# C's rows in a ring of six, and five B rows for GpSimd's drives in the two middle batches

**Profiler page.** One profiled execution on the slowest core, in us unless ns is written; L12 is line 12 of the kernel. 1 busy time (PEld: TensorE's weight loads), 2 busy tenths in 40 slices (PEclk: granted clock), 3 DMA queues, 4 the chain that ended last, 5 costly groups with the idle time before them and its releaser, 6 DMA issues.

```text
span 2003.5 us, 25091 instructions
## 1 busy us (share of the span) xinstructions
PE 1794.9 (90%) x9090; PEld 1172.4 (59%) x9090; DVE 1720.6 (86%) x1332; ACT 1336.0 (67%) x1926; POOL 1642.7 (82%) x508
## 2 busy tenths in 40 slices
PE   8778888887789899898899899899899999998999
PEld 3346666665555555555555555565677777765554
DVE  3699999999899999998899999998899999994111
ACT  3486667666577777766677777766877777773332
POOL 0298999987999999999999999999899999996100
PEclk9898999889789999999899999999999999999999
DMA  4655665686686677697776777697777777776100
GB/s 155 220 200 204 205 210 204 211 305 246 234 296 207 239 243 248 215 330 267 259 220 221 245 236 240 213 335 249 221 240 240 241 241 241 241 251 221 51 32 32
DMA packets 121691, 446.17 MB, mean 223 GB/s; under 512 B 10592, under 2 KB 43616, under 8 KB 88800
## 3 DMA queue, kind: packets, MB, share of 16 engines
q1 hardware_dynamic: 114800, 419.93, 59.8%
q0 software_dynamic: 6768, 24.64, 6.3%
HBM read 381.62 MB, written 62.91 MB: 222 GB/s over the span
## 4 chain that ended last, share of the span: by engine, by line
PE 39%; DVE 27%; issue 14%; POOL 12%; ACT 5%; DMA 3%; DVEq 0%; SPq 0%; POOLq 0%; ACTq 0%
DVE state L1323 16%; PE bank_a L665 10%; POOL prod L1461 9%; PE y_ps L606 9%; DVE row L1305 7%; PE row L600 3%; PE bank_b L665 3%; DVE conv L1297 3%; PE row L687 3%; PE row L563 2%; PE bank_b L520 2%; POOL drive_rows L1453 2%; DMA yy_d<-yy 2%; ACT decay L1018 2%; PE bank_a L676 1%
## 5 line engine op out<-in xcount | busy, mean ns | idle before, releaser
L1461 POOL TENSOR_TENSOR prod<-state,c_rows 128x2048 f32<-128x2048 f32 x256 | 1168.6, 4571 | 121.9 <-DVE state L1323 71.5
L1323 DVE TENSOR_TENSOR_SCAN state<-decay,row 128x1024 f32<-128x1024 f32 x365 | 830.3, 2283 | 23.0 <-POOL prod L1461 7.8
L606 PEld LDWEIGHTS y_ps<-ident,prod 128*128 128x128 f32 x4096 | 488.3, 146 | 293.8 <-issue 153.7
L606 PE MATMUL y_ps<-ident,prod 128*128 128x128 f32 x4096 | 559.1, 283 | 89.0 <-POOL prod L1461 88.7
L1018 ACT ACTIVATE decay<-delta,a 128x1024 f32<-128x1024 f32 x365 | 411.6, 1140 | 54.0 <-DVE state L1323 53.4
L1305 DVE TENSOR_TENSOR row<-du,row 128x1024 f32<-128x1024 f32 x301 | 364.3, 1210 | 28.2 <-PE row L563 28.0
L665 PE MATMUL bank_a<-w_o,xnT 128*128 128x512 f32 x816 | 380.8, 596 | 7.0 <-ACT sums L1085 7.0
L1453 POOL TENSOR_TENSOR drive_rows<-du,b_rows 128x1024 f32<-128x1024 f32 x147 | 355.3, 2417 | 6.9 <-DMA b_rows<-bc_d 6.9
L1323 DVE TENSOR_TENSOR_SCAN state<-row,drive_rows 128x1024 f32<-128x1024 f32 x147 | 334.1, 2272 | 11.4 <-POOL prod L1461 7.9
L1018 ACT ACTIVATE row<-delta,a 128x1024 f32<-128x1024 f32 x147 | 164.2, 1117 | 205.4 <-DVE state L1323 205.3
L563 PE MATMUL row<-parts,sel 96*128 96x512 bf16 x602 | 188.0, 394 | 70.1 <-DVE state L1323 63.8
(11 more groups left out here) (162 smaller groups left out, 1913.5 us busy)
## 6 DMA issues: line engine op xcount, KB each, us to landing
c_rows<-bc_d SPq DMA_DIRECT2D x256, 1024.0 KB, 5.8
xrow<-in_x SPq DMA_DIRECT2D x32, 512.0 KB, 8.2
skip<-u_d SPq DMA_DIRECT2D x32, 512.0 KB, 8.1
yy_d<-yy SPq DMA_DIRECT2D x32, 512.0 KB, 9.8
u_d<-conv SPq DMA_DIRECT2D x24, 512.0 KB, 7.5
ctx<-u_d SPq DMA_DIRECT2D x48, 256.0 KB, 6.8
x<-in_x SPq DMA_DIRECT2D x24, 512.0 KB, 10.6
x<-yy_d POOLq DMA_DIRECT2D x24, 512.0 KB, 9.6
```

The source lines that it names most:

```text
L606: last = nc.tensor.matmul(y_ps[:, i * P:(i + 1) * P], source[:, i * P:(i + 1) * P], ident[:, :], start=(first and i % (H // P) == 0), stop ...
L1323: nc.vector.tensor_tensor_scan(state[:, q % STATES, :], factor, term, 0.0, ALU.mult, ALU.add).then_inc(scan_done, 1)
L1461: nc.gpsimd.tensor_tensor(prod[:, i:i + 2, :], state[:, i:i + 2, :], c_rows[:, i:i + 2, :], ALU.mult).then_inc(prod_ready, 1)
```

**Old kernel.**

| | us |
|---|---|
| median of three runs | 2007.42 |
| profiled execution: its own time | 2005.32 |
| profiled execution: span | 2003.5 |
| TensorE busy | 1794.9 (90%) |
| VectorE busy | 1720.6 (86%) |
| GpSimd busy | 1642.7 (82%) |
| ScalarE busy | 1336.0 (67%) |
| DMA c_rows<-bc_d, issue to landing, median | 5.8 |

**Computes.**

```python
x_dbl = einsum('ke,bel->bkl', x_proj_w, u)     # dt_lo (32 rows), Bm (16 rows), Cm (16 rows)
delta = softplus(einsum('er,brl->bel', dt_proj_w, dt_lo) + dt_proj_b)
def step(state, (d_t, B_t, C_t, u_t)):
    state = state * exp(d_t[..., None] * A) + (d_t * u_t)[..., None] * B_t[:, None, :]
    y_t = einsum('ben,bn->be', state, C_t)
y = (scan of step + D * u) * silu(z)           # z = layernorm(x)
x = x + y
x = x + ffn(layernorm(x))                      # 1024 x 1024 weight, plus top 2 of 8 rank-8 experts
```

**Patch.** The ring c_rows has six places in place of four, and each pair of C rows is issued for one pair of steps further on. In the second and third batch, GpSimd makes the drives of rows 1, 3, 8, 11 and 14 in every block; before, it made those of 1, 3, 6, 8, 11 and 14 in blocks 0 to 5 of a batch and of 1, 3, 6, 11 and 14 in blocks 6 and 7. Block 0 of the first batch goes from six rows to five as well. Row steps that leave GpSimd's list go to TensorE's spread and VectorE's drive. To hold it in SBUF, b_rows has five places in place of six, parts has one copy in place of two (a new batch's parts are first made in conv and moved by one ScalarE instruction a batch), bT lies in other tiles, and the places of some tiles of the end are different.

```diff
-RING, DECAYS, STATES, PRODS, DRIVES = 4, 3, 4, 4, 2
+RING, DECAYS, STATES, PRODS, DRIVES = 6, 3, 4, 4, 2
+FROM_PARTS = 3
-B_ROWS = (1, 3, 6, 8, 11, 14)
+KEPT = 5
+B_ROWS = [(1, 3, 6, 11, 14), (1, 3, 8, 11, 14), (1, 3, 8, 11, 14), (1, 3, 6, 11, 14)]
-ON_POOL = [... if ON_PE[E] else tuple(n for n in B_ROWS if n != 8 or len(HALVES[E]) > 1) for E in range(NBLK)]
+ON_POOL = [... if ON_PE[E] else B_ROWS[E // NE] for E in range(NBLK)]
...
-        parts = sb("parts", [96, 2, L], BF16)
+        parts = sb("parts", [96, L], BF16)
+        new_parts = conv[0:96, 0, :].bitcast(BF16)[:, 0:L]
-        bT = sb("bT", [P, NE, 2 * DS])
-        b_rows = sb("b_rows", [P, len(B_ROWS), L])
+        b_rows = sb("b_rows", [P, KEPT, L])
...
                 if m % 2 and E * DS + m > 1:
-                    load_c((E * DS + m + 1) // 2)
+                    load_c((E * DS + m + RING - 3) // 2)
...
+                source = new_parts if E and E % NE == 0 and n < FROM_PARTS else parts
+                if E and E % NE == 0 and n >= FROM_PARTS:
+                    pe.wait_ge(parts_moved, E // NE)
                 after(pe, scan_done, q - 1)
                 for h in range(2):
-                    last = nc.tensor.matmul(row[n % 2][:, half(h)], sel[...], parts[:, E // NE % 2, half(h)], start=True, stop=True)
+                    last = nc.tensor.matmul(row[n % 2][:, half(h)], sel[...], source[:, half(h)], start=True, stop=True)
...
+            def move_parts(b):
+                act.wait_ge(split_done, b)
+                act.wait_ge(b_ready, R_BEFORE[b * NE])
+                nc.scalar.activation(parts[:, :], new_parts[:, :], ACT.Copy).then_inc(parts_moved, 1)
...
             def section(E, m):
+                if b and r == 0 and m == 0:
+                    move_parts(b)
```

More of the change, by code:

```diff
@@ L104 @@
 POOL_ROWS = {0: (1, 6, 11, 14), B - 1: (1, 6, 14)}
-ON_POOL = [(1, 14) if E == NE - 1 else (1, 6, 14) if E == NE - 2 else POOL_ROWS[E // NE] if ON_PE[E] else tuple(n for n in B_ROWS if n != 8 or len(HALVES[E]) > 1) for E in range(NBLK)]
+ON_POOL = [(1, 14) if E == NE - 1 else (1, 6, 14) if E == NE - 2 else POOL_ROWS[E // NE] if ON_PE[E] else B_ROWS[E // NE] for E in range(NBLK)]
 P_STEPS = [(E, n) for E in range(NBLK) for n in ON_POOL[E]]
@@ L160, in program @@
         xd = sb("xd", [P, L])
-        parts = sb("parts", [96, 2, L], BF16)
+        parts = sb("parts", [96, L], BF16)
+        new_parts = conv[0:96, 0, :].bitcast(BF16)[:, 0:L]
         xrow = sb("xrow", [P, L])
-        gsum, gmean, gsq, glnvar, grstd, gbias = (sb(n, [P, 1]) for n in ("gsum", "gmean", "gsq", "glnvar", "grstd", "gbias"))
+        gstats = sb("gstats", [P, 6])
+        gsum, gmean, gsq, glnvar, grstd, gbias = (gstats[:, i:i + 1] for i in range(6))
         a = sb("a", [P, NE, DS + 1])
-        bT = sb("bT", [P, NE, 2 * DS])
         sel = sb("sel", [96, DS], BF16)
         c_rows = sb("c_rows", [P, RING, L])
-        b_rows = sb("b_rows", [P, len(B_ROWS), L])
+        b_rows = sb("b_rows", [P, KEPT, L])
         drive_rows = sb("drive_rows", [P, DRIVES, L])
@@ L191, in program @@
         gT = sb("gT", [NH + 1, P])
-        eps, unit, rowsum, nmean, sumsq, lnvar, rstd, nbias, egap, esum, gate1, pause = (sb(n, [P, 1]) for n in (
-            "eps", "unit", "rowsum", "nmean", "sumsq", "lnvar", "rstd", "nbias", "egap", "esum", "gate1", "pause"))
+        stats = sb("stats", [P, 12])
+        eps, unit, rowsum, nmean, sumsq, lnvar, rstd, nbias, egap, esum, gate1, pause = (stats[:, i:i + 1] for i in range(12))
         row = [stack.enter_context(nc.psum_tensor(f"row{i}", [P, L], FP32)) for i in range(2)]
@@ L216, in program @@
         c_in = [sem(f"c_in{i}") for i in range(RING // 2)]
-        b_in = [sem(f"b_in{i}") for i in range(len(B_ROWS))]
+        b_in = [sem(f"b_in{i}") for i in range(KEPT)]
         u_out = [sem(f"u_out{i}") for i in range(2)]
@@ L228, in program @@
             "end_begun", "end_step", "end_done", "end_x", "end_u", "end_used"))
-        split_high, split_rest, split_mid, split_rest2, split_done = (sem(n) for n in (
-            "split_high", "split_rest", "split_mid", "split_rest2", "split_done"))
+        split_high, split_rest, split_mid, split_rest2, split_done, parts_moved = (sem(n) for n in (
+            "split_high", "split_rest", "split_mid", "split_rest2", "split_done", "parts_moved"))
         first_split = sem("first_split")
@@ L266, in yy_place @@
             k = j - FIRST_TAIL - 1
-            return b_rows[:, k, :] if k < len(B_ROWS) else drive_rows[:, k - len(B_ROWS), :]
+            return b_rows[:, k, :] if k < KEPT else (drive_rows[:, 0, :], c_rows[:, NK, :], c_rows[:, NK + 1, :])[k - KEPT]
         def front_bank(E, i):
@@ L275, in diagonal, with bT @@
                 return w_o[:, DIAGONALS[0].index(n), :]
-            return (b_rows[:, 1, :], b_rows[:, 3, :], b_rows[:, 4, :], conv[:, 0, :])[DIAGONALS[b].index(n)]
+            return (b_rows[:, 1, :], b_rows[:, 3, :], ctx[:, NK - 1, :], conv[:, 0, :])[DIAGONALS[b].index(n)]
+        def bT(b):
+            return (w_x if b else xnT)[:, :, 0:2 * DS]
         def duT(E):
@@ L349, in load_c @@
                 rows = bc_d[b, DS + n:DS + n + 2, :].rearrange("(o n) l -> o (n l)", o=1)
-                sp.dma_start(c_rows[:, s:s + 2, :].rearrange("p n l -> p (n l)"), rows.to_broadcast([P, 2 * L])).then_inc(c_in[k % 2], 16)
+                sp.dma_start(c_rows[:, s:s + 2, :].rearrange("p n l -> p (n l)"), rows.to_broadcast([P, 2 * L])).then_inc(c_in[k % (RING // 2)], 16)
             def load_b(b, i):
                 sp.wait_ge(bc_out, 16 * (b + 1))
-                if (b * NE, B_ROWS[i]) not in P_INDEX:
+                n = B_ROWS[b][i]
+                if (b * NE, n) not in P_INDEX:
                     return
-                last = max([0] + [P_INDEX[s] + 1 for s in P_STEPS if s[0] < b * NE and s[1] == B_ROWS[i]])
+                last = max([0] + [P_INDEX[s] + 1 for s in P_STEPS if s[0] < b * NE and s[1] == B_ROWS[s[0] // NE][i]])
                 after(sp, pool_drive, last)
-                sp.dma_start(b_rows[:, i, :], bc_d[b, B_ROWS[i]:B_ROWS[i] + 1, :].to_broadcast([P, L])).then_inc(b_in[i], 16)
+                sp.dma_start(b_rows[:, i, :], bc_d[b, n:n + 1, :].to_broadcast([P, L])).then_inc(b_in[i], 16)
             def store_yy(E):
@@ L382, in load_yy @@
                 sp.wait_ge(scan_done, NBLK * DS)
+                sp.wait_ge(prod_ready, NBLK * DS // 2)
                 sp.dma_start(yy_place(j), yy_tiles[j]).then_inc(yy_tail[j - FIRST_TAIL - 1], 16)
@@ L419, in _ @@
             load_c(1)
-            for i in range(2, len(B_ROWS)):
+            load_c(2)
+            for i in range(2, KEPT):
                 load_b(0, i)
@@ L430, in section @@
                         store_bc(b + 1)
-                    for i, n in enumerate(B_ROWS):
+                    for i, n in enumerate(B_ROWS[b]):
                         if m == max(n + 1, 6 + i):
@@ L467, in section @@
                 if E == NBLK - 1 and m == 6:
-                    for j in range(FIRST_TAIL + 1, FIRST_TAIL + 1 + NK):
+                    for j in range(FIRST_TAIL + 1, FIRST_TAIL + NK):
                         load_x(j)
+                if E == NBLK - 1 and m == 14:
+                    sp.wait_ge(b_ready, R_INDEX[K_STEPS[-1]] + 1)
+                    load_x(FIRST_TAIL + NK)
             for E in range(NBLK):
@@ L560, in spread @@
                     pe.wait_ge(split_done, E // NE)
+                source = new_parts if E and E % NE == 0 and n < FROM_PARTS else parts
+                if E and E % NE == 0 and n >= FROM_PARTS:
+                    pe.wait_ge(parts_moved, E // NE)
                 after(pe, scan_done, q - 1)
                 for h in range(2):
-                    last = nc.tensor.matmul(row[n % 2][:, half(h)], sel[:, n:n + 1].to_broadcast([96, P]), parts[:, E // NE % 2, half(h)], start=True, stop=True)
+                    last = nc.tensor.matmul(row[n % 2][:, half(h)], sel[:, n:n + 1].to_broadcast([96, P]), source[:, half(h)], start=True, stop=True)
                 last.then_inc(b_ready, 1)
@@ L916, in begin_conv @@
                         act.wait_ge(u_out[U % 2], 16 * (U // 2))
+                    if U % 2 == 0:
+                        new_parts_free(E // NE)
                     nc.scalar.activation(conv[:, U % 2, H:H + NC - 1], bias.to_broadcast([P, NC - 1]), ACT.Copy)
@@ L958, in split_first @@
                 act.wait_ge(xd_copied, 2 * b + 2)
-                after(act, b_ready, R_BEFORE[(b - 1) * NE])
-                nc.scalar.activation(parts[:, b % 2, :], xd[0:96, :], ACT.Copy).then_inc(split_high, 1)
+                nc.scalar.activation(new_parts[:, :], xd[0:96, :], ACT.Copy).then_inc(split_high, 1)
             def split_second(b):
@@ L965, in split_second @@
                 for p in (32, 64):
-                    last = nc.scalar.activation(parts[p:p + 32, b % 2, :], xd[p:p + 32, :], ACT.Copy)
```

(38 more changed lines are left out.)

**Forecast.** The prediction took VectorE to bound the full middle blocks, with idle time mostly at batch changes. It summed 15.7 us of drives plus 1 us of moves less 8 us returned to +8.7 us, so 2016 us, range 2003 to 2025 us.

**After the run.** About level: a run takes 0.27% less time than it did.

The changed kernel takes 2002.07 us (median of 13 runs, 2000.15 to 2005.87) against 2007.75 us for the kernel before in the same comparison (13 runs). The ratio is 0.9973, with a 95% interval of 0.9964 to 0.9981: faster by 0.27%, where 2016 us was forecast.

What follows compares the result with a forecast made beforehand.

Steps and rivals of the forecast that it cites:

- a cost of 16.7 us and a return of 8 us: Whole kernel: 15.7 us of VectorE drives plus 1 us for moves of parts, less 8 us returned at batch changes and end.
- VectorE bounds the full middle blocks, so a drive taken from GpSimd costs there: Middle batches: VectorE busy 54.35 of 55 us, GpSimd has slack, so VectorE's added drives count in full, 15.7 us.
- 13 x 1.21 = 15.7 us, and 1 us for the moves of parts: Twelve middle blocks and the first: one added VectorE drive each at 1.21 us; ScalarE's three moves perhaps 1 us in all.
- The ring gives back 4 us at the batch change read and 4 us at all other places: Earlier C rows return 4 us at one batch change, and 4 us at the other two and the last batch together.
- That GpSimd's waits for C's rows would nearly vanish: Ring of six issues C rows one pair of steps, some 7 us, earlier, so GpSimd's waits for them should nearly vanish.
- the 6.9 us of waits for C's rows and the 6.0 us of waits for products: At the batch change, GpSimd's wait for C and VectorE's wait for products; 4 us was counted back there.
- In the full blocks the earlier C rows are worth nothing: Full middle blocks: VectorE does not wait for GpSimd there, so earlier C rows return nothing.
- The rival named, that GpSimd's relief at the batch changes returns more than it costs: After batch changes: 31.4 us less GpSimd work and no C waits return over 15.7 us; about 1998 us; no chance stated.

**Why the prediction was wrong.**

The measured time is 2002.07 us, a ratio of 0.9973 (0.9964 to 0.9981); 2016 us was predicted, with a range of 2003 to 2025 us. The main cause of the outcome is the ring of six: with only the ring put back to four, the changed kernel took 2014.23 us, 12.2 us more. With the ring of six and GpSimd's old list of six drives it took 1991.74 us, 15.4 us less than the 2007.17 us of the kernel before; that kernel keeps only five B rows and multiplies row 6 in the place of row 8, so it could not be used, and it holds the rest of the change too. The new list of five then gives 10.3 us of the 15.4 us back. The forecast had a cost of 16.7 us and a return of 8 us. (The time of a block, of 32 in order, is that from one gated y to the next in the profiled execution.)

- **"VectorE bounds the full middle blocks, so a drive taken from GpSimd costs there": right.** Blocks 9, 13 and 18 took 0.97 to 1.11 us more with the five rows, whether the ring had four or six places. GpSimd got 34 us lighter in its drives (355.3 to 321.5 us), and with the ring put back to four it waited that much more for VectorE (71.5 us before, 105.9 us after).
- **"13 x 1.21 = 15.7 us, and 1 us for the moves of parts": too large.** The list of five rows, put on the ring of six, costs 10.3 us (1991.74 to 2002.07 us), and on the ring of four, with all else of the change, 7.1 us, against 16.7 us in the sum. A drive's record is 1.21 us, but what it adds is the distance by which it shifts the next start. In step 6 of block 12 the kernel before ran the scan of step 5, a few small instructions and the scan of step 6:

```profile
761.21 2.29 DVE L1323 TENSOR_TENSOR_SCAN state<-decay,row 128x1024 f32<-128x1024 f32 x1
763.42 0.17 DVE L1337 MAX8 top<-hl 128x8 f32<-128x8 f32 x1
...
763.98 2.29 DVE L1323 TENSOR_TENSOR_SCAN state<-row,drive_rows 128x1024 f32<-128x1024 f32 x1
```

  The changed kernel has the added drive between them:

```profile
762.43 2.29 DVE L1354 TENSOR_TENSOR_SCAN state<-decay,row 128x1024 f32<-128x1024 f32 x1
764.63 1.21 DVE L1336 TENSOR_TENSOR row<-du,row 128x1024 f32<-128x1024 f32 x1
765.76 0.17 DVE L1368 MAX8 top<-hl 128x8 f32<-128x8 f32 x1
...
766.32 2.29 DVE L1354 TENSOR_TENSOR_SCAN state<-decay,row 128x1024 f32<-128x1024 f32 x1
```

  From scan to scan it is 2.77 us before and 3.89 us after, so the drive adds 1.12 us, for the small instructions stand between it and the scan that needs it. A drive directly ahead of its own scan takes 1.24 us from start to start (759.97 to 761.21 us of the kernel before). At the 1.0 to 1.1 us that blocks 9, 13 and 18 lost, thirteen drives would come to 13 to 14 us. Block 11 got no longer by the five rows (57.76 to 57.50 us with the ring of six), and blocks 14 and 22, where VectorE does not get another drive, got 0.4 and 0.7 us shorter, so not every added drive was paid for. A separate price of the moves of parts was not measured; the first gated y came 1.4 us later in all, and 1.1 us of that stands with the old list too.

- **"The ring gives back 4 us at the batch change read and 4 us at all other places": the step that failed, and the larger of the two errors.** Alone it gave 12.2 us (2014.23 us with the ring put back to four, 2002.07 us with six), and together with all of the change but the new list 15.4 us. With the old list, in the trace: 7.3 us at the batch change read, blocks 14 to 16 (172.9 to 165.5 us), in place of 4; and at the other places 3.4 us at block 7, 2.0 us at blocks 22 and 23 and 3.8 us at block 31, less 1.1 us at block 0, in place of 4. Block 31's share includes 1.2 us that stayed with the ring of four. That GpSimd's waits for C's rows would nearly vanish was right: the trace of the changed kernel lists none.
- **Why it was too small.** The estimate took the 6.9 us of waits for C's rows and the 6.0 us of waits for products as they are printed, and discounted them; for the other two batch changes and the last batch it read no row at all. The listings hide part of the lateness. At block 31 the trace gave a wait of 5.45 us to a scan of VectorE, and 3.92 us of it was the C rows. And a late product makes the next ones late: it releases the next C load, the transpose into y and the scan that reuses its state, so at block 7 GpSimd waited 3.4 us once for C, and VectorE then 2.3 us for the product and 2.0 us for TensorE's next drive. How the 7.3 us at blocks 14 to 16 divide among such waits was not worked out.
- **"In the full blocks the earlier C rows are worth nothing": right.** Blocks 9, 13 and 18 are the same with six and with four places to 0.03 us. The kernel before, with only the four context tiles of blocks 7 and 15 and the four x tiles of block 31 issued later, shows it from the other side: its listing still has 24.4 of the 27.9 us of C waits, and yet it won 7.7 us (1999.48 us).
- **The rival named, that GpSimd's relief at the batch changes returns more than it costs: wrong in its cause.** With the ring put back to four and the light list kept, the kernel took 2014.23 us, slower than before (1.0032, 1.0021 to 1.0042), and blocks 14 to 16 took 171.9 us together against 172.9 us before, so the lighter list returned about 1 us there. That the C waits are what is returned was right.

A part as large as half of the 15.4 us has a shown origin: with a ring of four and only these context and x tiles issued later, the kernel took 1999.48 us, 7.7 us less than before, and 2.6 us less than the changed kernel. Block 7 took 54.2 us and block 31 46.8 us, as with the ring of six (54.5 and 46.8 us), and the C load that had held GpSimd up at block 7 landed in 4.7 in place of 12.2 us. C's rows were late there because they left behind 2 MB of other loads on the same queue. The Trainium skill's page "DMA: Bandwidth & Descriptors", in "Queues, rings and completion order", says that the descriptors of one queue are consumed in ring order on each DMA engine; the trace agrees, with 12.2 and 11.5 us from issue to landing behind the bursts of blocks 7 and 31 against a median of 5.8 us. No run put the two kinds of load on different queues, so the order on the queue and the load on the shared DMA engines are not told apart. What makes C's rows late at blocks 14 and 22, where other loads are issued, was not tried, nor were the moved bursts together with the ring of six.

**What to carry to other kernels.**

A listing of waits prices a deeper ring badly in both directions: with the large loads moved, the listing still had 24.4 of 27.9 us of C waits and 7.7 us were won all the same, and those that counted cost more than their own length and in part bore another name. Look for the stretches in which the bounding engine is not full, and count the whole of what it lacks there against the full stretches, as the most that can come back (advice that no run here put to the test). Where a small periodic load shares a queue with rare large ones, move the large ones or load one period further ahead; here moving them took no SBUF and gave more (1999.48 us) than the whole change (2002.07 us). And test the two halves of a mixed change alone, as here the half that paid for the SBUF room took back two thirds of the gain (10.3 of 15.4 us).

**What the runs showed of the hardware.**

Blocks 1 to 5 and 24 to 30, each 50 to 53 us long, agree among the five kernels within 0.4 us, and half of them within 0.04 us, so a per-block table finds 1 us in 2000. Not every block is so even: block 6 took 52.2 us in three kernels and 53.6 and 54.0 us in two with a ring of four. A C load of 1 MB landed in 5.8 us in the median of the kernel before and in 15.9 us at most, in block 15, issued 3 to 4 us after four context tiles. VectorE's instructions overlap at their ends in the records: a scan recorded with 2.29 us is followed 2.20 us after its start by an instruction that doesn't need it, while a drive of 1.21 us delays its own scan by 1.24 us. The Trainium skill's page "VectorE: DVE Perf Modes", in "The DRAIN you can't avoid", says that the next instruction starts when the pipe of the earlier one is empty, and earlier where it is not held. These 2.20 us against 2.29 us agree with the second half of it.
